# Deeper look-ahead in the attention of a graph network, and 32 row buffers for its gathers

## What was changed

Layer 0 gets 32 row buffers, used in a ring across both directions, a fourth bank for open sums (eight groups), and adds the sums three quads back instead of two until the first tile block is done. Attention 2 gets 32 row buffers, which TensorE's sums free; attention 1 keeps 16, which VectorE's messages free. In both attentions one-hots are made six quads ahead (ring of eight), turned five ahead and evicted four ahead (ring of four), and the source scores are picked three quads ahead; ScalarE copies them out of PSUM to a ring of four in SBUF, from which VectorE adds them. Messages have a ring of three quads, sums one of six banks, and sums are added two quads behind. In the first part of the sort ScalarE makes four of ten columns of one of the products that VectorE made alone. The blocks of tiles at the end of layer 0 use two banks for turned features in place of one. In the diff "..." also stands for removed lines that the listing above shows.

```diff
+ACT_COLS = 4
...
-SUMS0 = 6
+SUMS0 = 8
+ROWS0 = 2 * SLOTS
+ROWS2 = 2 * SLOTS
+OH_QUADS = 8
+OHT_QUADS = 4
+SUMS = 6
+AHEAD = {"oh": 6, "turn": 5, "evict": 4, "score": 3}
...
+        selected = [bank[i][:, QUAD * P // 2:QUAD * P // 2 + QUAD * HEADS] for i in range(2)]
...
         def sum0(g):
-            return bank[4 + g // 2 % 3][:, g % 2 * (HALF + 1):(g % 2 + 1) * (HALF + 1)]
+            return bank[4 + g // 2 % 4][:, g % 2 * (HALF + 1):(g % 2 + 1) * (HALF + 1)]
...
+        def row0(n):
+            return (rows0 if n % ROWS0 < SLOTS else more_rows0)[:, n % SLOTS, :]
+        def row_slots(o, c, n):
+            if o == "1":
+                a = c % SLOTS
+                return (rows_near if a < SLOTS // 2 else rows_far)[:, a % (SLOTS // 2):a % (SLOTS // 2) + n, :]
+            a = c % ROWS2
+            half = (rows_near[:, :, :].rearrange("p a c -> p (a c)") if a < SLOTS else
+                    given[:, :, :].rearrange("p a c -> p (a c)"))[:, 0:SLOTS * W2]
+            return half.rearrange("p (a c) -> p a c", c=W2)[:, a % SLOTS:a % SLOTS + n, :]
+        def landing(o, c):
+            if o == "1":
+                return gathered[c % SLOTS], 16 * (2 * CHUNKS // ROWS0 + c // SLOTS + 1)
+            n = c % ROWS2
+            return gathered[n], 16 * (2 * CHUNKS // ROWS0 + (ROUNDS if n < SLOTS else 0) + c // ROWS2 + 1)
...
+        oh_more = given_flat[:, SLOTS // 2 * W1:SLOTS // 2 * W1 + SLOTS * P].rearrange("p (a c) -> p a c", c=P)
+        def oh_quad(q):
+            return (oh if q % OH_QUADS < UNROLL else oh_more)[:, q % UNROLL * QUAD:(q % UNROLL + 1) * QUAD, :]
+        def msg_quad(q):
+            return msg_far if q % 3 == 2 else msg_near[:, q % 3 * QUAD:(q % 3 + 1) * QUAD, :]
...
+        s_edge = after_gains(4 * QUAD * HEADS).rearrange("p (a c) -> p a c", a=4)
...
             def gather_layer0(phase, order, table):
                 for c in range(CHUNKS):
                     if c in CUT:
                         pool.wait_ge(edges_sorted, phase * 2 + CUT.index(c) + 1)
-                    pool.wait_ge(chunks_summed, phase * CHUNKS + c + 1)
-                    gather(table, rows0[:, c % SLOTS, 0:HALF], order, c)
+                    n = phase * CHUNKS + c
+                    if n == SLOTS:
+                        pool.wait_ge(rows_made, 1)
+                    if n >= ROWS0:
+                        pool.wait_ge(chunks_summed, n + 1 - ROWS0)
+                    gather(table, row0(n)[:, 0:HALF], order, c, gathered[n % ROWS0])
             def gather_layer1(o, table, width):
                 for c in range(CHUNKS):
                     if c >= SLOTS and o == "1":
                         pool.wait_ge(msg_ready[o], c + 1 - SLOTS)
-                    elif c >= SLOTS:
-                        pool.wait_ge(sum_ready[o], (c - SLOTS) // GP + 1)
-                    gather(table, row_slots(c % SLOTS, 1)[:, 0, 0:width], "S", c)
+                    elif c >= ROWS2 and o == "2":
+                        pool.wait_ge(sum_ready[o], (c - ROWS2) // GP + 1)
+                    gather(table, row_slots(o, c, 1)[:, 0, 0:width], "S", c, landing(o, c)[0])
...
+                    if part == 0 and j < ACT_COLS:
+                        last = nc.scalar.activation(oh_i1[n % RING][:, j, :], oh_lane[n % RING][:, j, :], ACT.Copy,
+                                                    scale=half_f[:, c:c + 1])
...
-                def one_hots(q, u):
-
-                    side = u % 2 * QUAD
-                    if not isinstance(q, int) or q >= 2:
+                def one_hots(q):
+                    side = q % 2 * QUAD
+                    if q >= 2:
                         act.wait_ge(oh_ready[o], q - 1)
+                    if q >= OH_QUADS:
+                        act.wait_ge(sum_ready[o], 2 * (q - OH_QUADS) + 2)
                     for k in range(QUAD):
                         last = nc.scalar.activation(off_by[:, side + k, :], iota_f[:, 0:P], ACT.Abs, scale=-1.0,
-                                                    bias=s_lo["S"][:, bass.ds(q * QUAD + k, 1)])
+                                                    bias=s_lo["S"][:, q * QUAD + k:q * QUAD + k + 1])
                     last.then_inc(off_made[o], 1)
                     act.wait_ge(off_made[o], q + 1)
-                    nc.scalar.activation(oh[:, u % UNROLL * QUAD:(u % UNROLL + 1) * QUAD, :], off_by[:, side:side + QUAD, :], ACT.Relu,
+                    nc.scalar.activation(oh_quad(q), off_by[:, side:side + QUAD, :], ACT.Relu,
                                          scale=-1.0, bias=ones[:, 0:1]).then_inc(oh_ready[o], 1)
...
+                def evict(turn, score):
+                    act.wait_ge(turn_psum[o], turn + 1)
+                    if turn < QUADS:
+                        nc.scalar.activation(ohT[:, turn % OHT_QUADS, :], turned[turn % 2], ACT.Copy).then_inc(ohT_ready[o], 1)
+                    if 0 <= score < QUADS:
+                        if score >= 4:
+                            act.wait_ge(z_ready[o], score - 3)
+                        n = QUAD * heads
+                        nc.scalar.activation(s_edge[:, score % 4, 0:n], selected[score % 2][:, 0:n], ACT.Copy).then_inc(ssrc_ready[o], 1)
+                def weights(q):
                     act.wait_ge(lrelu_ready[o], q + 1)
-                    nc.scalar.activation(e_att[:, u % 2, 0:QUAD * heads], lrelu[:, u % 2, 0:QUAD * heads], ACT.Exp,
+                    nc.scalar.activation(e_att[:, q % 2, 0:QUAD * heads], lrelu[:, q % 2, 0:QUAD * heads], ACT.Exp,
                                          scale=-1.0).then_inc(e_ready[o], 1)
...
                 act.wait_ge(dense_psum[o], T)
...
+                for q in range(-AHEAD["oh"], QUADS):
+                    if 0 <= q + 1 < QUADS:
+                        weights(q + 1)
+                    turn = q + AHEAD["evict"]
+                    if 0 <= turn < QUADS + AHEAD["turn"] - AHEAD["score"]:
+                        evict(turn, turn + AHEAD["score"] - AHEAD["turn"])
+                    if q + AHEAD["oh"] < QUADS:
+                        one_hots(q + AHEAD["oh"])
...
-                def transposed(q, u):
+                def transposed(q):
                     pe.wait_ge(oh_ready[o], q + 1)
                     for k in range(QUAD):
...
+                        upper = oh_quad(q)[:, k, :].bitcast(BF16)[:, 1:2 * P:2]
+                        last = nc.tensor.transpose(turned[q % 2][:, k * P:(k + 1) * P], upper, ident_bf[:, :])
+                    return last
+                def source_scores(q, tiles):
                     pe.wait_ge(ohT_ready[o], q + 1)
                     if q == 0:
                         pe.wait_ge(s_split, int(o))
                     for k in range(QUAD):
                         for f in range(3):
-                            last = nc.tensor.matmul(bank[2 + u % 2][:, k * heads:(k + 1) * heads], ohT[:, u % 2, k * P:(k + 1) * P],
+                            last = nc.tensor.matmul(selected[q % 2][:, k * heads:(k + 1) * heads], ohT[:, q % OHT_QUADS, k * P:(k + 1) * P],
                                                     s_parts[:, f, bass.ds(tiles[k // 2], 1), 0:heads].rearrange("p t h -> p (t h)"),
                                                     start=(f == 0), stop=(f == 2))
-                    last.then_inc(ssrc_ready[o], 1)
-
-                def sums(q, u):
+                    return last
+                def sums(q):
                     for k in range(QUAD):
+                        g = q * 2 + k // GP
                         if k % GP == 0:
-                            pe.wait_ge(sum_free[o], q * 2 + (k // GP + 1))
+                            pe.wait_ge(sum_free[o], g + 1)
                         pe.wait_ge(msg_ready[o], q * QUAD + (k + 1))
-                        m = msg[:, u % 2 * QUAD + k, 0:width]
+                        m = msg_quad(q)[:, k, 0:width]
                         if o == "1":
-                            lanes, rows = oh[:, u * QUAD + k, :], m
+                            lanes, rows = oh_quad(q)[:, k, :], m
                         else:
-                            lanes, rows = m[:, 0:P], row_slots(u * QUAD + k, 1)[:, 0, 0:width]
-                        mm = nc.tensor.matmul(bank[4 + u % 2 * 2 + k // GP][:, 0:width], lanes, rows,
+                            lanes, rows = m[:, 0:P], row_slots(o, q * QUAD + k, 1)[:, 0, 0:width]
+                        mm = nc.tensor.matmul(bank[2 + g % SUMS][:, 0:width], lanes, rows,
                                               start=(k % GP == 0), stop=(k % GP == GP - 1))
                         if k % GP == GP - 1:
                             mm.then_inc(sum_ready[o], 1)
...
+                for q in range(-AHEAD["turn"], QUADS):
+                    turn, score = q + AHEAD["turn"], q + AHEAD["score"]
+                    if score >= 0 and score % 4 == 0 and score < QUADS:
+                        tiles = tile_numbers(mybir.EngineType.PE, "S", TILE_AT + 2 * score, min(8, GROUPS - 2 * score))
```

(102 more changed lines are left out.)

86 lines of the change are left out of this document (27 added, 59 removed).

## The computation

```python
# N = 3125 nodes of 256 values, E = 53125 edges (src, dst), sorted by dst
h = relu(layernorm(x))
# layer 0: weighted means over edges, one half of the features in each direction
x_fwd = segment_sum(w * h[dst, :128], src) / clip(deg_src, 1)
x_bwd = segment_sum(w * h[src, 128:], dst) / clip(deg_dst, 1)
x = x + concat(x_fwd, x_bwd)
# layer 1: 8 attention heads of 64 (attention 1), then one of 256 (attention 2)
def gat(h, W, b, a, g, beta):
    h = h @ W.T + b
    score = (h @ a[:d])[src] + (h @ a[d:])[dst]
    e = exp(-leaky_relu(score, 0.2))
    s = segment_sum(e[:, None] * h[dst], src)
    return layernorm(s) * g + beta
x = x + elu(gat(concat([elu(gat(relu(layernorm(x)), *head)) for head in heads]), *out_layer))
```

## Baseline

| | us |
|---|---|
| time, median of 3 (range) | 3149.69 (3148.36 to 3149.78) |
| the profiled execution's own time / its span | 3149.92 / 3148.1 |
| TensorE busy | 2366.7 (75%) |
| VectorE busy | 2207.6 (70%) |
| GpSimd busy | 2063.1 (66%) |
| ScalarE busy | 1571.9 (50%) |
| VectorE busy in the first 400 us (first sort) | 382.70 |
| TensorE / VectorE / GpSimd busy from 480 to 800 us (layer 0, S) | 278.97 / 268.10 / 253.56 |
| the same from 1860 to 2250 us (attention 1) | 343.57 / 319.13 / 297.09 |
| the same from 2450 to 2990 us (attention 2) | 393.52 / 226.96 / 394.86 |

### One profiled run, no edit

One profiled execution on the slowest core, in us unless ns is written; L12 is line 12 of the kernel. 1 busy time (PEld: TensorE's weight loads), 2 busy tenths in 40 slices (PEclk: granted clock), 3 DMA queues, 4 the chain that ended last, 5 costly groups with the idle time before them and its releaser, 6 DMA issues. The chain is left out here.

```text
span 3148.1 us, 49065 instructions
## 1 busy us (share of the span) xinstructions
PE 2366.7 (75%) x16450; PEld 1809.1 (57%) x16450; DVE 2207.6 (70%) x4504; ACT 1571.9 (50%) x4501; POOL 2063.1 (66%) x2003
## 2 busy tenths in 40 slices
PE   1777689889898789865668788898873777777762
PEld 1677688878887688853344444444432555555551
DVE  9999888878887688842236688788879634434337
ACT  0454466656665566643333455454534555555444
POOL 1010277777777777777774677777756577777772
PEclk7999899988999799965559899999996887788875
DMA  2001011111112411122226677777770233333353
GB/s 62 1 1 43 17 45 45 46 47 46 46 47 45 49 44 46 45 65 51 52 52 88 186 208 210 208 208 212 208 155 12 67 106 106 105 106 106 106 97 57
DMA packets 114124, 271.18 MB, mean 86 GB/s; under 512 B 33519, under 2 KB 50646, under 8 KB 113878
## 3 DMA queue, kind: packets, MB, share of 16 engines
q0 software_dynamic: 89088, 245.53, 31.5%
q1 hardware_dynamic: 24790, 22.50, 2.2%
HBM read 251.48 MB, written 16.42 MB: 85 GB/s over the span
## 5 line engine op out<-in xcount | busy, mean ns | idle before, releaser
L367 POOL DMA_INDIRECT rows_near<-table_a,s_idx_S x464 | 534.2, 1151 | 227.6 <-issue 113.7
L991 DVE TENSOR_TENSOR work<-work,bank 128x129 f32 (+2 forms) x928 | 390.6, 421 | 300.4 <-PE bank L688 207.2
L367 POOL DMA_INDIRECT rows_near<-table_b,s_idx_D x464 | 499.1, 1076 | 141.5 <-issue 104.6
L367 POOL DMA_INDIRECT rows_near<-table,s_idx_S x464 | 448.9, 967 | 155.2 <-issue 121.6
L367 POOL DMA_INDIRECT given<-table,s_idx_S x464 | 447.1, 964 | 141.4 <-issue 127.4
L688 PE MATMUL bank<-rows_near,oh 128*128 128x129 f32 x1856 | 385.5, 341 | 179.6 <-ACT rows_near L474 146.6
L674 PE MATMUL bank<-scratch 128*128 128x224 bf16 (+1 forms) x2520 | 404.6, 271 | 110.1 <-DVE scratch L966 76.6
L793 PE MATMUL bank<-scratch,oh 128*128 128x512 f32 x928 | 450.2, 630 | 19.0 <-DVE scratch L1148 19.0
L674 PE MATMUL bank<-rows_near,sort_ring 128*128 128x224 bf16 (+1 forms) x2520 | 400.9, 269 | 67.3 <-ACT sort_ring L465 38.8
L688 PEld LDWEIGHTS bank<-rows_near,oh 128*128 128x128 f32 x1856 | 295.5, 227 | 257.0 <-ACT rows_near L474 191.1
L563 ACT ACTIVATE e_att<-lrelu 128x32 f32<-128x32 f32 (+1 forms) x232 | 50.4, 217 | 601.9 <-DVE lrelu L1137 601.9
(11 more groups left out here) (191 smaller groups left out, 4466.4 us busy)
## 6 DMA issues: line engine op xcount, KB each, us to landing
rows_near<-table_a,s_idx_S POOLq DMA_INDIRECT x464, 2.7
rows_near<-table_b,s_idx_D POOLq DMA_INDIRECT x464, 2.6
rows_near<-table,s_idx_S POOLq DMA_INDIRECT x464, 3.5
given<-table,s_idx_S POOLq DMA_INDIRECT x464, 3.6
table<-scratch SPq DMA_DIRECT2D x25, 260.0 KB, 2.1
table<-scratch SPq DMA_DIRECT2D x25, 128.5 KB, 2.3
xs<-in_x SPq DMA_DIRECT2D x1, 3072.0 KB
out_x<-scratch SPq DMA_DIRECT2D x24, 128.0 KB, 1.7
```

Source lines behind the costliest of these rows:

```text
L367: nc.gpsimd.indirect_dma_start(out=to, out_offset=None, in_=table[:, :], in_offset=bass.IndirectOffsetOnAxis(ap=s_idx[order][:, c:c + 1], ...
L991: v.tensor_add(a, a, psum).then_inc(sum_free[o], 1)
```

## Measured

The kernel now needs 0.51% more time.

The changed kernel takes 3163.73 us (median of ten runs, 3154.13 to 3168.17) against 3148.54 us of the kernel before, timed beside it. The ratio is 1.0051, with a 95% interval of 1.0037 to 1.0064: it is slower by about half a per cent. The profiled execution has a span of 3157.2 us.

The account below looks back on a forecast made before the run. GpSimd's own gathers were taken as the floor of the four gather stages; removable buffer waits and the sort's share made at most 116 us, of which two thirds, 78 us, gave 3072 us, range 3025 to 3120.

Parts of the forecast that it names:

- GpSimd is the limiting engine of the four stages: Gather stages: GpSimd is hardly ever free, and its own work, 1.39 us a gather in layer 0, is an unchanged floor.
- 22.3 + 3.4, 31.1, 22.0 and 3.3 us of its idle time: Layer 0's two directions, attention 2 and attention 1: GpSimd idle times read as waits for row buffers, which the change removes.
- The term of the sum that was to bring 103 us: Waits removed in the gather stages: 28.7 and 40.1 us in layer 0, 28.5 in attention 2, 5.4 in attention 1.
- four tenths of a multiply of 814 ns in 42 batches: First sort: this share of VectorE's work goes to ScalarE and saves 13.7 us.
- the longer start: Both attentions: the deeper look-ahead lengthens each one's start by a few us.
- two thirds of the sum: Whole kernel: some waits only move to VectorE and TensorE, so 78 us of at most 116 us is gained.
- The named way to the other side: Waits mirror VectorE or TensorE as limit; extra evictions and longer starts cost some 15 us, 3165 us; slower 0.06.

## Afterwards

### Why the prediction was wrong

**The main cause.** The kernel's four gather stages are as long as GpSimd's gathers, and these never waited for anything that the change gives them. Put back to 16 buffers, the changed kernel took 3166.0 us, 1.0039 of the kernel before against 1.0051 with 32: no difference beyond the intervals. With 111 of the 1856 gathers left out and all other work kept it took 3014.7 us, 151 us less on the same chip; 150 us had been worked out from the length of the gathers alone. Look-ahead and buffers can only remove waits behind such a chain. What was left to see is what the change did to the chain itself. The sort lets it start 13.9 us earlier. But VectorE's new order in layer 0 holds one gather up for 12.5 us in place of 0.94 (16 us lost by that order alone), and with the new attention more of attention 1's gathers are held up (12 to 17 us lost with it). That is why the kernel became half a per cent slower.

**Where the half per cent comes from.** The sort's part alone gives a ratio of 0.9957 (14 us gained). VectorE's new order in layer 0 alone (sums added three quads back at first, tile numbers loaded behind the one-hots) gives 1.0050 (16 us lost): one gather takes 12.5 us in place of 0.95. The new attention costs 12 to 17 us: putting the old one back lowers the ratio from 1.0051 to 0.9998, 17 us, and two pairs of kernels, each timed on one chip and alike but for the attention (in the first pair also but for the rings), differ by 12 us each (3166.0 and 3153.9 us; 3158.4 and 3146.7 us). Attention 1's gathers show about 9 us of it, 602.0 to 606.8 us against 593.3 to 597.9. The sum, -14 + 16 + 12 to 17, is 14 to 19 us, within the 12 to 20 us that the interval leaves for the loss. The traces place less of it: the start some 14 us earlier, direction S 13 us longer in the mean of the kernels with the new order, attention 1 9 us longer, 8 us together. The rest is not placed; the time between and behind the stages, 287 to 297 us from trace to trace, is too uneven to show it. With the old attention and the old order of layer 0, and the rest of the change kept, the ratio is 0.9970 (0.9960 to 0.9980), where the sort alone has 0.9940 to 0.9974.

**Step by step.**

- That GpSimd is the limiting engine of the four stages, and that the change does not lower its own work: right, as the 151 us show that went with 111 gathers. That the change could raise this work was not considered, and it did: the gathers' busy time in direction S of layer 0 went from 534.2 to 546.2 us, in attention 1 from 453.7 to 461.0 us.
- That 22.3 + 3.4, 31.1, 22.0 and 3.3 us of its idle time were waits for buffers, worth 103 us when scaled to whole stages: wrong, and this is the step that failed. They were pieces of the fixed gap. Idle time divided by the count is 0.30 us in every group, whichever releaser it is put down to: 114.0 / 374, 109.8 / 360, 43.3 / 142, 55.5 / 182. A real wait would have raised some of these quotients. The term of the sum that was to bring 103 us brought nothing.
- That four tenths of a multiply of 814 ns in 42 batches are 13.7 us: right. The first gather starts 13.9 us earlier, and alone this part is worth 0.43%.
- That the longer start costs each attention a few us: the loss is in another place. VectorE's message multiplications hold up 91 gathers of attention 1 (longer than 0.98 us) in place of 58, and no longer start shows in the stretch between the two attentions, 151.8 to 153.3 us with the new one and 150.4 to 153.2 us with the old.
- That two thirds of the sum would remain: a flat discount stood where VectorE's effect on the gathers should have been worked out. The rows had it: the mean gather took 0.95 us in attention 2, but 1.15 and 1.06 us in the two directions of layer 0.
- The named way to the other side, 3165 us, came close in its time (3163.7 us), but by luck and not by its cause: it took VectorE or TensorE for the limit and extra evictions for the cost. Neither is the limit; with fewer gathers they finished the same instructions 145 us sooner by the span.

**How VectorE reaches into the chain.** In the timelines a held-up gather ends 0.82 us after the end of an operation of VectorE. Nearly always that is the operation that ran when the gather began: so it is for 261 of the 262 gathers over 0.98 us in direction S of the kernel before, and for all 58 in its attention 1. In that kernel the 1856 gathers keep GpSimd busy for 1929.3 us, by estimate 175 us more than they would at 0.945 us each; these hold-ups, and no waits for buffers, were what lengthened the chain. The fourth gather of direction S in the changed kernel is the exception. The operation is the last of a chain of 12 us: 355.88 + 12.52 is 0.82 us past 366.77 + 0.81. With the sums added two quads back the chain ends at 363.36 us, and the gather at 364.19. With the old order and the old attention in the changed kernel the gather takes 1.45 us. The Trainium skill, page "SBUF — State Buffer", section "Who interferes with whom", says that VectorE and GpSimd share a pair of SBUF ports as an exclusive lock, and that a VectorE instruction with two SBUF inputs contends with a GpSimd instruction that reads SBUF. The trace agrees in that these `TENSOR_TENSOR` operations read two tiles in SBUF and the gather reads its indices there. It differs from the same section's remark that in a probe `tensor_tensor` was not seen to stall DMA: here it holds up the gathers that GpSimd issues, and the measurement decides. The lock itself no run here shows; that VectorE's order is what holds up the fourth gather, the runs do show. Why gathers were let through between two operations elsewhere, and this one not within its chain, is open. So is which part of the new attention shifts VectorE's multiplications onto more gathers.

### What to carry to other kernels

Divide a group's idle time by its count before calling it a wait: a quotient that is the same in every stage, whoever is named as releaser, is a fixed gap and can't be bought back with buffers. Where one engine works through its queue gap after gap, first prove it by leaving out a few of its instructions; then fewer or shorter instructions there help, or an earlier start, not more look-ahead elsewhere. And before taking pauses out of VectorE, look at what GpSimd does in them: a pause may be what lets a gather through.

### What was not expected of the hardware

- A gather of 128 rows that nothing holds up costs GpSimd 0.95 us and a gap of 0.30 us, with rows of 128, 257 or 520 values alike; that is 1.25 us a chunk, 464 x 1.25 = 580 us, against 594.8 and 583.4 us in attention 1 and 2 of the kernel before.
- One gather was held up through a whole chain of VectorE's operations: 12.5 us in every trace with the new order of layer 0 and the later adding, 7.5 us where only the later adding was taken back, and never over 2.2 us in the kernels with the old order.
